# Two-layer transformer kernel: six kinds of VectorE work move behind an addition in the 32-head attention

## The edit

In the 32-head stage VectorE's part of `lnb`, `lnd`, `q1`, `k1`, `v1` and `at` moves one place later: behind `add_max` of the next place (and behind `attended`, in odd places from the fifth), ahead of `max1`. That is `lnb` of the second sequence's LayerNorm to place 2, its `lnd` to 3, `q1` to 4, `k1` to 5, `v1` to 7, `at` of the first sequence to 12, `lnb` and `lnd` of the first sequence's next LayerNorm to 14 and 15. The other engines' lists, and the items `lna`, `lnc` and `pj`, stay.

```diff
+HELD_KINDS = ("lnb", "lnd", "q1", "k1", "v1", "at")
+HELD = {_w + 1: [_m for _m in _l if _m[0] in HELD_KINDS] for _w, _l in AFTER_AT1.items() if _w < 16}
+HELD_ITEMS = [_m for _l in HELD.values() for _m in _l]
...
                         add_max(u - 1)
                     if u >= 5 and u % 2:
                         attended((u - 5) // 2)
+                    for item in HELD.get(u, []):
+                        stage(item)
                     if u < W1G:
                         max1(u)
...
                     for item in ORDER:
-                        stage(item)
+                        if item not in HELD_ITEMS:
+                            stage(item)
```

## What the kernel has to compute

```python
h = _layernorm(x) * (1 + ca) + sa
qkv = h @ W_attn + b_attn                      # 256 -> 3 x 256, 32 heads of 8
scores = jnp.einsum('bhqd,bhkd->bhqk', q, k) / jnp.sqrt(jnp.float32(D))
scores = jnp.where(causal, scores, jnp.float32(MASKED_BIAS))
scores = scores + alibi * m
probs = jax.nn.softmax(scores, axis=-1)
attn = jnp.einsum('bhqk,bhkd->bhqd', probs, v)
x = x + ga * (attn @ W_proj + b_proj)
h = _layernorm(x) * (1 + cb) + sb              # then the feed-forward part
```

## The kernel as it stood

| | us |
|---|---|
| time, median of 3 (2864.16 to 2867.82) | 2867.35 |
| profiled execution, its own time | 2871.97 |
| its span | 2869.4 |
| TensorE busy | 2429.5 (85%) |
| VectorE busy | 2211.6 (77%) |
| ScalarE busy | 1657.3 (58%) |
| GpSimd busy | 1522.5 (53%) |

### Profiler output for the unedited kernel

One profiled execution on the slowest core, in us unless ns is written; L12 is line 12 of the kernel. 1 busy time (PEld: TensorE's weight loads), 2 busy tenths in 40 slices (PEclk: granted clock), 3 DMA queues, 4 the chain that ended last, 5 costly groups with the idle time before them and its releaser, 6 DMA issues.

```text
span 2869.4 us, 71711 instructions
## 1 busy us (share of the span) xinstructions
PE 2429.5 (85%) x22617; PEld 1825.2 (64%) x22617; DVE 2211.6 (77%) x5896; ACT 1657.3 (58%) x5029; POOL 1522.5 (53%) x1932
## 2 busy tenths in 40 slices
PE   3698888898888988989889888898888888888988
PEld 2367665676655856667566676667665676655856
DVE  7787777868778686877878768787777878778686
ACT  3684547735477364863658545684457735477354
POOL 2584347833487244862458524684347833487244
PEclk7899999999999999999999999999999999999999
DMA  6100100001000100001000010000100001000110
GB/s 235 68 5 9 47 5 17 5 18 40 5 14 5 31 28 16 2 9 31 24 17 5 5 36 19 17 5 5 48 7 17 5 14 44 5 13 5 31 28 9
DMA packets 60843, 68.08 MB, mean 24 GB/s; under 512 B 6505, under 2 KB 53226, under 8 KB 60043
## 3 DMA queue, kind: packets, MB, share of 16 engines
q1 hardware_dynamic: 60430, 63.07, 7.1%
HBM read 46.20 MB, written 16.85 MB: 22 GB/s over the span
## 4 chain that ended last, share of the span: by engine, by line
PE 47%; DVE 20%; issue 13%; POOL 9%; ACT 7%; DVEq 1%; POOLq 0%; ACTq 0%
PE banks L731 11%; PE banks L733 11%; PE banks L732 11%; POOL arena L1283 5%; PE banks L789 2%; DVE small L1501 2%; PE banks L988 2%; ACT arena L1157 2%; POOL arena L1299 2%; PE banks L745 1%; ACT arena L1140 1%; DVE arena L1387 1%; DVE qsm L1489 1%; DVE hf L1376 1%; DVE arena L1412 1%
## 5 line engine op out<-in xcount | busy, mean ns | idle before, releaser
L1341 POOL TENSOR_TENSOR farena<-farena 128x256 f16<-128x256 f32 x352 | 240.0, 685 | 496.9 <-ACT farena L1228 496.9
L1283 POOL TENSOR_SCALAR arena<-arena,small 128x128 f32<-128x128 f32 (+1 forms) x516 | 397.2, 781 | 97.6 <-DVE small L1427 97.4
L1332 POOL TENSOR_TENSOR arena<-arena 128x1024 f16<-128x1024 f32 x128 | 273.0, 2133 | 318.2 <-ACT arena L1173 318.0
L732 PE MATMUL banks<-htl,whi 128*128 128x256 f16 x1536 | 427.4, 278 | 0.0
L731 PE MATMUL banks<-hth,whi 128*128 128x256 f16 x1536 | 427.0, 278 | 0.1
L733 PE MATMUL banks<-hth,wlo 128*128 128x256 f16 x1536 | 427.0, 278 | 0.0
L1219 ACT ACTIVATE farena<-banks 128x256 f32<-128x256 f32 x352 | 134.7, 383 | 317.5 <-PE banks L733 263.4
L1166 ACT ACTIVATE arena<-banks 128x1536 f32<-128x1536 f32 x128 | 185.8, 1451 | 227.8 <-PE banks L996 227.8
L1299 POOL TENSOR_TENSOR arena<-arena 128x384 f32<-128x384 f32 x262 | 262.3, 1001 | 43.0 <-DVE arena L1400 42.7
L1157 ACT ACTIVATE arena<-arena,small 128x128 f32<-128x128 f32 (+1 forms) x516 | 279.6, 556 | 0.0
L731 PE MATMUL banks<-whi,hth 128*128 128x512 f16 (+2 forms) x652 | 225.3, 352 | 28.3 <-PEq L582 28.3
(11 more groups left out here) (223 smaller groups left out, 8177.2 us busy)
## 6 DMA issues: line engine op xcount, KB each, us to landing
arena<-in_wall_dram SPq DMA_DIRECT2D x16, 730.0 KB, 6.1
gate<-gates_dram SPq DMA_DIRECT2D x32, 256.0 KB, 3.5
stacks<-vl SPq DMA_DIRECT2D x48, 128.0 KB, 2.6
qst<-stacks SPq DMA_DIRECT2D x128, 48.0 KB
kst<-stacks SPq DMA_DIRECT2D x128, 48.0 KB
xin<-in_x_dram SPq DMA_DIRECT2D x18, 256.0 KB, 2.8
stacks<-q1h SPq DMA_DIRECT2D x32, 128.0 KB, 2.4
out_dram<-xs SPq DMA_DIRECT2D x16, 256.0 KB, 2.5
```

The source lines that it names most:

```text
L732: nc.tensor.matmul(dst, lhs[0], rhs[1], start=False, stop=False, skip_group_check=skip)
L1283: nc.gpsimd.tensor_scalar(a, a, ri0[:, y, 2 * t + k:2 * t + k + 1], None, ALU.mult).then_inc(p_norm.handle, 1)
L1332: nc.gpsimd.tensor_tensor(p1l[:, y, 0:1024], p1[:, y, 0:1024], p1h[:, y, 0:1024], ALU.subtract).then_inc(lo_pool.handle, 1)
L1341: nc.gpsimd.tensor_tensor(fl[:, z, :], fa[:, (n - 1) % 3, :], fh[:, z, :], ALU.subtract)\
```

## Measured

Run time went down by 0.59%.

The changed kernel takes 2851.88 us (median of 5 runs, 2843.98 to 2855.7) against 2867.56 us in 5 runs of the kernel before beside it: 15.7 us less, a ratio of 0.9941 with a 95% interval of 0.993 to 0.9952. Its profiled execution took 2855.7 us, with a span of 2853.6 us. Lines of `kernel.py` behind the new ones move by 3, or by 5 behind line 1541: `add_max` is L1492, the first reduction of the maxima L1500, the split of the maxima L1511, the low half L1372, the normalisation L1621.

A forecast was written before the change was run, and what follows sets the result against it. The 32-head stage was taken as bound by a VectorE-TensorE loop. Gains of 1.0, 1.1, 0.3 and 0.7 us less 0.6 for collisions give about 2.5 us a pair, 20 us in eight pairs: 2847 us, range 2831 to 2863.

The forecast's parts named there:

- The first LayerNorm: 32-head stage: addition ahead of the normalisation gains the loop 0.33 us, earlier transposes 0.7 us more; 1.0 us a pair.
- Query and key: Low halves behind the addition: next turn and addition run during ScalarE's copy, 0.6 us where two follow; 1.1 us a pair.
- Value and attended values: Their low halves behind the addition: with the next place free, the maximum moves by only 0.1 us; 0.3 us a pair.
- the loop that the prediction counted: Low-half places: scores, attending, projection, ScalarE's high half, low half, addition; 5.52 us from one addition to the next.
- The second LayerNorm: Its pieces behind the addition in the 32-head stage were to gain 0.7 us a pair.
- collisions with GpSimd: Allowance taken off the sum of gains for a pair in the 32-head stage: 0.6 us.
- The way to the other side: GpSimd's subtraction stretches VectorE's splits, 0.88 us in each of five places, 4.4 us a pair; about 2882 us; slower 0.08.

## Review

### Why the prediction was right in its direction and its size, and where its sum was not

**The main cause of the measured outcome.** VectorE now adds the turned maximum before it takes an item with a wait, and TensorE's next matmuls, projections among them, start sooner. Counted from the first maximum of a pair, the maximum of place 13 starts 2.65 us sooner than before: 1.83 us of this come with the low halves alone behind the addition, 0.71 us with the LayerNorm pieces alone. Of the 2.65 us, 1.87 us are given back one place on, where the normalisation of the second LayerNorm takes 2.54 us instead of 0.73 us, and 0.92 us come back at place 15. What reaches the feed-forward is 1.52 us a pair, 12.2 us in eight pairs, of the 15.7 us measured; the other 3.5 us are not assigned. So the low halves carry the gain: with them alone the kernel took 2845.12 us, 23.1 us less than before (some 15 us in the places, some 8 us behind the last moved item, where the granted clock is higher), while with the LayerNorm pieces alone it took 2870.37 us, against 2868.24 us before.

**The forecast of 2847 us (2831 to 2863) holds**, but as a sum of terms of which some were too large and some too small. They sum to 2.5 us a pair, and 1.52 us reach the feed-forward. That the sum is not further off is in part luck, since the errors have both signs.

- *The first LayerNorm, 1.0 us a pair (0.33 us from the addition, 0.7 us from the transposes): right as a mechanism, and a little too large.* In the changed kernel the maximum starts 0.33 us sooner at place 2 and 1.05 us sooner at place 3. With the LayerNorm pieces alone 0.71 us of it are left from place 4 on: in the fourth pair the query's projection starts 1.24 us sooner than before, but its first matmuls run while the granted clock is at half (0.42 us each instead of 0.27 us), and it ends only 0.75 us sooner. The prediction also said why so little comes of a wait of 4.34 us on TensorE: the reduction still stands behind the normalisation. With the LayerNorm pieces alone TensorE's wait for the addition, summed over the program, fell from 113.0 to 66.2 us and the kernel was no faster.
- *Query and key, 1.1 us: too large.* With these two alone it is 0.72 us. The loop from addition to addition falls from 5.52 to 4.93 us once, at the key's place. At the query's place the reduction gains nothing, since the low half now stands ahead of it: the shift is 0.10 us at place 3, ahead of the move, and 0.10 us at place 4.
- *Value and attended values, 0.3 us: too small.* With these two alone it is 0.98 us, or 1.14 us counted from place 3, ahead of both moves. Some 0.6 us comes at place 13: the attended values' place is followed by the output projection, and the same loop is shortened there (in the fourth pair VectorE waits 0.26 us for the projection's end, where it waited 0.81 us). Nearly as much comes by place 9, and not by the loop that the prediction counted: GpSimd's subtraction starts sooner, and the split of place 8 (the short VectorE instruction that takes the f16 part of a maximum) meets less of it and takes 0.50 us instead of 1.08 us. That is a collision that came out well, by luck.
- *The second LayerNorm, a gain of 0.7 us: the step that failed.* It costs about 1 us a pair (1.87 lost at place 14, 0.92 back at place 15). The prediction left room for collisions with GpSimd, 0.6 us a pair over all places, a figure that it took from no row, and did not ask which item would meet the subtraction. The trace of the kernel before had the sign: the same two instructions take 0.73 us in the second LayerNorm and 2.59 us in the first, where the subtraction starts 0.01 us ahead of them. With this one normalisation back ahead of its addition it takes 0.73 us again, and the kernel took 2839.78 us, 12 us less than the changed one.
- *The way to the other side*, 0.88 us more in each of five places from splits under GpSimd's subtraction, did not come in the sum: the splits take 53.7 us over the program, before 54.1 us. But the sum hides two shifts that cancel: with the LayerNorm pieces alone the splits take 60.2 us, with the low halves alone 48.3 us. In the mean of the changed kernel's pairs the splits of places 6, 8 and 10 fall from 1.08 us to between 0.50 and 0.58 us, and those of places 3, 9, 11 and 15 grow, at place 15 from 0.19 to 0.65 us. The prediction did not work out that they would cancel.
- *The clock was not in the sum.* It decides much of what the variants gain: with the query's and key's halves alone the places gain 0.76 us a pair and the feed-forward starts 2.42 us sooner, because in six of eight pairs the granted clock stays full (2.4 GHz) at the end of the stage. From the last addition to the first product of the feed-forward it is then 4.48 us, and 6.84 us in a pair where the clock is at half (1.2 GHz). In the changed kernel the clock is at half in the query's projection; the addition behind it comes 20.0 us after the first maximum where the clock is back in time and at up to 22.9 us where it is not.

Nine matmuls added to fill TensorE's wait ahead of the first LayerNorm's transposes moved the fall of the clock, and did not win time: 2851.08 us, against 2851.88 us. What makes the clock fall in one pair and not in the next is open. With the query's and key's halves alone, TensorE was busy for 1.31 us of the 2 us in which the clock began to fall in one pair, and for 1.30 us of the same 2 us in a pair in which it stayed.

The Trainium skill, "SBUF — State Buffer", section "Who interferes with whom", says that VectorE's `tensor_scalar` can enter a mode that takes the port pair shared with GpSimd, and that the one that comes second waits until the first has finished. The trace agrees: the second piece of the normalisation in place 14, which starts behind GpSimd's subtraction, takes 2.22 us and ends 0.14 us behind it, and the first piece, which starts ahead of it, takes 0.40 us. The same skill, "TensorE: Matmul & The Clock Gate", section "What's actually happening", says that the array's clock is set by how busy TensorE has been of late. The trace shows its two levels, 1.00 and 0.50, and not what decides at the end of this stage.

### What to carry to other kernels

When an in-order engine holds up another with an item that itself waits, put the short step that releases the other engine first; but count the gain on the loop that closes, not on the wait that vanishes (68 us of wait on TensorE went here, for 15.7 us of time). Then look, item by item, at what each one runs against in its new place: one move of the eight, which put two short instructions 0.4 us nearer to the start of GpSimd's subtraction, cost 12 us, and the trace before the change showed the same two instructions short in one place and long in another. And where variants of an order add up in the places (the turns of the loop) but not in the time, compare equal stretches of one run at both levels of the clock.

### What the runs showed of the hardware

- Two instructions of VectorE on 128x256 f32, 0.73 us together, take 2.54 us when GpSimd's subtraction of 128x1024 starts between their starts; whether they meet turned on a start 0.18 us ahead of the subtraction instead of 0.57 us ahead of it.
- A split of the maxima on 128x8, 0.20 us when it is clear of that subtraction, takes 1.08 us when it starts 1.10 us behind the subtraction's start and 0.50 us when it starts 1.68 us behind it; it ends with the subtraction, within 0.1 us, in both.
- In one execution the granted clock falls to half in some pairs and not in others at the end of the 32-head stage, behind the same instructions, and the stretch from the last addition to the first product of the feed-forward then lasts 6.84 us instead of 4.48 us.
